# Reordering the head of an adaLN transformer block: far bias rows, transposes and transfer order

### Which function is being tuned?

```python
mod = (_silu(L0_c) @ L0_wmod).reshape(L0_c.shape[0], 6, 1, -1)
sa, ca, ga, sb, cb, gb = (mod[:, 0], mod[:, 1], mod[:, 2], mod[:, 3], mod[:, 4], mod[:, 5])
h = _layernorm(x, axis=-1) * (1 + ca) + sa
# attention, 16 heads of 64
q, k, v = shape(h @ Wq), shape(h @ Wk), shape(h @ Wv)
scores = jnp.einsum('bhqd,bhkd->bhqk', q, k)
position_bias = rel_emb[rp_bucket].transpose(2, 0, 1)[None]   # bucket of key position - query position
weights = jax.nn.softmax(scores + position_bias, axis=-1)
context = jnp.einsum('bhqk,bhkd->bhqd', weights, v)
x = x + ga * (context @ Wo)
h = _layernorm(x, axis=-1) * (1 + cb) + sb
# two routed experts (top 1) and a shared one, 128 -> 512 -> 128 with relu
x = x + gb * (routing_output + shared)
```

### Which lines change?

Far rows: the rows of all 16 heads went from SBUF to a scratch tensor in memory and from there into `op_b`. Now the rows of heads 0 and 1 are copied straight from `far_stage` to `op_b`; those of heads 2 to 15 still take the way through memory, later. Their constants are worked out on VectorE in fewer steps instead of on GpSimd. Relative positions: their matmuls and the exponential behind them stand ahead of the modulation and of the transposes. The transposes of both halves follow one another. Transfers: buckets come ahead of the first weights, key rows are split after 4 heads, and pair 0's v and o weights, pair 3's weights and the rest of `wmod` are requested later. In the first pair, the rest of projection (0, 1) goes ahead of a rough score.

```diff
-WARM_HEAD = (11, 3, 2, 2, 4, 3)
+WARM_HEAD = (8, 5, 2, 4, 5, 3)
...
-                    masks[p, part] = 1
+                    masks[p, part] = 1 - 2 * part
...
         @block.sync
...
             sp.dma_start(x[:, :].rearrange("p (t d) -> p t d", d=D), x_d).then_inc(x_in, 16)
+            sp.dma_start(buckets[:, :], consts["buckets"]).then_inc(buckets_in, 16)
             load_pair(0, 0, WV)
-            sp.dma_start(buckets[:, :], consts["buckets"]).then_inc(buckets_in, 16)
             sp.dma_start(indicator[:, :], consts["indicator"]).then_inc(indicator_in, 16)
             load_pair(1)
-            key_rows(1, 1 + FAR_ROWS, keyrows_in)
-            key_rows(0, 1, max_keys_in)
-            load_pair(0, WV)
+            key_rows(0, 1, slice(0, H), max_keys_in)
+            key_rows(1, 1 + FAR_ROWS, slice(0, FIRST_SLOTS), keyrows_in)
             load_pair(2)
-            load_pair(3)
-            sp.dma_start(wmod[:, 2 * D:], ins["wmod"][:, 2 * D:]).then_inc(wmod_rest_in, 16)
...
+            def far_rows_first(h):
+
+                o = cols_b(0, h)
+                sp.dma_start(op_b[FAR_ROW:B_ROWS, o:o + S],
+                             far_stage[h * FAR_ROWS:(h + 1) * FAR_ROWS, 0:S]).then_inc(far_in, 16)
+
+            sp.wait_ge(bias_row, 1)
+            sp.dma_start(bias_scratch, eb_row[:, :]).then_inc(bias_out, 16)
+            sp.wait_ge(far_step, 5)
+            far_rows_first(0)
+            far_rows_first(1)
+            sp.wait_ge(bias_out, 16)
+            biases_in(sp, 0)
             sp.wait_ge(qkv_hi, nth(0, 1))
             spread_a_hi(0, 0, first_spread)
-            sp.wait_ge(far_step, 8)
-            sp.dma_start(far_scratch.rearrange("(g p) c -> p g c", g=2),
-                         far_stage[:, :].rearrange("p (g c) -> p g c", g=2)).then_inc(far_out, 16)
-            sp.wait_ge(bias_row, 1)
-            sp.dma_start(bias_scratch, eb_row[:, :]).then_inc(bias_out, 16)
             spread_a_hi(0, 1, spread_a[0])
+            sp.dma_start(wmod[:, 2 * D:], ins["wmod"][:, 2 * D:]).then_inc(wmod_rest_in, 16)
             sp.wait_ge(*lo_part_done(0, 0))
             spread_a_lo(0, 0, first_spread)
-            sp.wait_ge(far_out, 16)
-            sp.dma_start(op_b[FAR_ROW:B_ROWS, :].rearrange("p (s c) -> p s c", c=2 * S)[:, :, 0:S],
-                         far_scratch.rearrange("(s p) c -> p s c", p=FAR_ROWS)).then_inc(far_in, 16)
             sp.wait_ge(*lo_part_done(0, 1))
             spread_b_parts(0, 0, first_spread)
             sp.wait_ge(first_mrow_done, 1)
             max_row_in(first_max_row, 0, 0).then_inc(first_mrow_in, 16)
-            sp.wait_ge(bias_out, 16)
-            biases_in(sp, 0)
             spread_a_lo(0, 1, spread_a[0])
             spread_b_parts(0, 1, spread_b[0])
+            sp.wait_ge(far_step, 6)
+            sp.dma_start(far_scratch.rearrange("(g p) c -> p g c", g=2),
+                         far_stage[:, :].rearrange("p (g c) -> p g c", g=2)).then_inc(far_out, 16)
+            load_pair(0, WV)
             max_rows_in(0)
             spread(1)
+            sp.wait_ge(far_out, 16)
+            sp.dma_start(op_b[FAR_ROW:B_ROWS, :].rearrange("p (s c) -> p s c", c=2 * S)[:, 2:H, 0:S],
+                         far_scratch.rearrange("(s p) c -> p s c", p=FAR_ROWS)[:, 2:H, :]).then_inc(far_in, 16)
+            load_pair(3)
+            key_rows(1, 1 + FAR_ROWS, slice(FIRST_SLOTS, H), keyrows_in)
             load_pair(4)
...
         @block.gpsimd
...
             pair_weights_lo(0, 0, WV)
-            pool.wait_ge(tables_in, 16)
-            far_constants()
+            pair_weights_lo(1)
             pair_weights_lo(0, WV)
-            pair_weights_lo(1)
             pair_weights_lo(2)
             lo_part(1, 1)
...
         @block.scalar
...
-                    if ph == 0 and half == 1:
-
-                        act.wait_ge(s["h32"], 1)
...
             qk_weights_hi(0)
+            act.wait_ge(rel_mm, 1)
+            act.activation(eb_row[:, :], WOUT[0:H, 0:OFFS], ACT.Exp).then_inc(bias_row, 1)
             act.wait_ge(mod_ready, 1)
             modulate_hi(0, 0, 1)
...
             pair_hi_part(0, 0)
             pair_hi_part(0, 1)
-            act.wait_ge(rel_mm, 1)
-            act.activation(eb_row[:, :], WOUT[0:H, 0:OFFS], ACT.Exp).then_inc(bias_row, 1)
             qk_weights_hi(1)
...
         @block.vector
...
-            normalise_rows(0, (0, 1))
+            normalise_rows(0)
             dve.wait_ge(mod_mm, 1)
             dve.tensor_copy(mod[:, 0:1], MOD_BANK[:, 0:1])
             dve.tensor_scalar(mod[:, 1:2], MOD_BANK[:, 1:2], 1.0, None, ALU.add)
             dve.drain().then_inc(mod_ready, 1)
-            normalise_rows(0, (2, 3))
-            modulated_rows(0, 0, 1)
+
+            both, rows = far[:, 0:2], far[:, 4:6]
             dve.wait_ge(far_mm, 1)
...
+            dve.reduce_sum(both, far_of[:, :].rearrange("p (g h) -> p g h", g=2), AXX).then_inc(far_step, 1)
+            dve.wait_ge(far_step, 2)
+            dve.tensor_copy(far_hi[:, :], both).then_inc(far_step, 1)
+            dve.wait_ge(far_step, 3)
+
+            dve.scalar_tensor_tensor(rows, far_hi[:, :], minus_lo, both, ALU.mult, ALU.add).then_inc(far_step, 1)
+
+            def far_rows(g):
+
                 dve.tensor_scalar(far_stage[:, g * S:g * S + S], indicator[:, :], far[:, 4 + g:5 + g], None,
                                   ALU.mult).then_inc(far_step, 1)
+
+            modulated_rows(0, 0, 1)
+            dve.wait_ge(far_step, 4)
+            dve.wait_ge(indicator_in, 16)
+            far_rows(0)
+            modulated_lo(0)
...
             first_tops(0)
+            far_rows(1)
             first_tops(1)
...
         @block.tensor
...
             keep_warm(PV, WARM_HEAD[1])
+            pe.wait_ge(buckets_in, 16)
+            pe.wait_ge(rel_step, 3)
+            pe.matmul(TURN[:, 0:H], select, rel[:, :], start=True, stop=True).then_inc(far_mm, 1)
+            pe.matmul(WOUT[0:H, 0:OFFS], rel[:, :], onehot, start=True, stop=True).then_inc(rel_mm, 1)
+            keep_warm(PV, WARM_HEAD[2])
             pe.wait_ge(wmod_in, 16)
             pe.wait_ge(silu, 4)
             modulation(0)
             modulation(1).then_inc(mod_mm, 1)
-            keep_warm(PV, WARM_HEAD[2])
-            pe.wait_ge(buckets_in, 16)
-            pe.wait_ge(rel_step, 3)
-            pe.matmul(TURN[:, 0:H], select, rel[:, :], start=True, stop=True).then_inc(far_mm, 1)
             turn_rows(0, 0)
+            turn_rows(0, 1)
             keep_warm(PV, WARM_HEAD[3])
-            turn_rows(0, 1)
-            pe.matmul(WOUT[0:H, 0:OFFS], rel[:, :], onehot, start=True, stop=True).then_inc(rel_mm, 1)
...
             project_rest(0, 0)
+            project_rest(0, 1)
             first_rough_scores(1, 0)
-            project_rest(0, 1)
...
             rough_scores(1, 0)
-            pe.wait_ge(bias_row, 1)
             rough_scores(1, 1)
             keep_warm(bank[0], WARM_HEAD[5])
             pe.wait_ge(keyrows_in, 16)
             pe.wait_ge(max_keys_in, 16)
-            pe.wait_ge(far_in, 16)
+            pe.wait_ge(far_in, 32)
```

More of the change, by code:

```diff
@@ L191, in adaln_program @@
         ident = tables[:, T_ID:T_ID + P]
-        part_hi, part_lo, head_is = tables[:, T_HI:T_HI + 1], tables[:, T_LO:T_LO + 1], tables[:, T_HEAD:T_HEAD + HALF]
+        minus_lo, head_is = tables[:, T_LO:T_LO + 1], tables[:, T_HEAD:T_HEAD + HALF]
         b1T, b2T, gateT = tables[:, T_B1:T_B1 + 12], tables[:, T_B2:T_B2 + 3], tables[:, T_GATE:T_GATE + 2]
@@ L367, in qk_hi @@
             return wqk_hi[:, o:o + count * P]
+        FIRST_SLOTS = 4
         def pair_loaded(n, part):
@@ L373, in pair_split @@
         def pair_split(n, part):
-            return w_lo_pool, 1 if n == 0 and part < WV else n + 2
+            return w_lo_pool, n + 1 + (n == 0 and part >= WV) * 2 + (n > 1)
         def biases_in(queue, n):
@@ L392, in load_pair, with key_rows @@
                 sp.dma_start(w_raw[:, cols], ins["w"][:, cols]).then_inc(*pair_loaded(n, end - P))
[L394 to L397, removed]
+            def key_rows(first, end, slots, signal):
+                sp.dma_start(op_b[M_ROW + first:M_ROW + end, :].rearrange("p (s c) -> p s c", c=2 * S)[:, slots, S:2 * S],
+                             consts["keyrows"][first:end, :].unsqueeze(1).to_broadcast(
+                                 [end - first, slots.stop - slots.start, S])).then_inc(signal, 16)
             sp.dma_start(x[:, :].rearrange("p (t d) -> p t d", d=D), x_d).then_inc(x_in, 16)
+            sp.dma_start(buckets[:, :], consts["buckets"]).then_inc(buckets_in, 16)
             load_pair(0, 0, WV)
-            sp.dma_start(buckets[:, :], consts["buckets"]).then_inc(buckets_in, 16)
             sp.dma_start(indicator[:, :], consts["indicator"]).then_inc(indicator_in, 16)
             load_pair(1)
-            key_rows(1, 1 + FAR_ROWS, keyrows_in)
-            key_rows(0, 1, max_keys_in)
-            load_pair(0, WV)
+            key_rows(0, 1, slice(0, H), max_keys_in)
```

(15 more changed lines are left out.)

### Where does the old version spend its time?

How to read it: one execution, slowest core, us unless ns; L and a number is a source line. 1 busy time by engine, 2 the same in 40 slices (tenths; PEclk the granted TensorE clock), 3 DMA queues, 4 the chain that set the end, 5 groups by cost and what they waited for, 6 DMA issues and landing times.

```text
span 144.9 us, 3506 instructions; the slowest of 8 cores (142.7 to 144.9 us)
## 1 busy us (share of the span) xinstructions
PE 132.4 (91%) x1328; PEld 72.4 (50%) x1331; DVE 122.4 (84%) x209; ACT 75.7 (52%) x149; POOL 99.6 (69%) x130
## 2 busy tenths in 40 slices
PE   6989999997979999999999899979599999999982
PEld 2433344372645647537457364556375894344430
DVE  1767979899999999999998999999995968796432
ACT  5136557847455564755945737737426511475530
POOL 1416055999999899999999999967927999000000
PEclk9999999999999999999999999999959999999999
DMA  4996899698028878595611840950000000000002
GB/s 117 192 199 216 172 199 210 140 270 191 19 49 174 199 182 180 117 223 117 155 44 43 175 98 1 204 106 1 0 5 0 0 5 0 0 0 2 5 0 72
DMA packets 11345, 14.78 MB, mean 102 GB/s; under 512 B 1408, under 2 KB 7968, under 8 KB 11328
## 3 DMA queue, kind: packets, MB, share of 16 engines
q1 hardware_dynamic: 11040, 14.33, 43.7%
q10 hardware_dynamic: 288, 0.23, 0.9%
HBM read 7.69 MB, written 0.55 MB: 57 GB/s over the span
## 4 chain that ended last, share of the span: by engine, by line
PE 53%; DVE 36%; issue 5%; ACT 3%; POOL 1%; DVEq 0%; ACTq 0%; POOLq 0%
DVE probs_lo L925 15%; DVE row_max L908 12%; PE twin L1068 5%; PE twin L1197 5%; PE twin L1208 5%; PE twin L1180 4%; PE twin L1291 3%; DVE v_lo L936 3%; PE twin L1241 2%; PE twin L1243 2%; PE twin L1242 2%; PE twin L1456 2%; PE twin L1442 2%; PE twin L1458 2%; PE twin L1445 2%
## 5 line engine op out<-in xcount | busy, mean ns | idle before, releaser
L561 POOL TENSOR_TENSOR probs<-probs,exp_bias 128x218 f32<-128x218 f32 (+1 forms) x62 | 43.1, 717 | 8.4 <-ACT probs L657 8.2
L657 ACT ACTIVATE probs<-twin 128x512 f32<-128x512 f32 x64 | 36.1, 595 | 13.2 <-PE twin L1208 12.7
L925 DVE TENSOR_TENSOR probs_lo<-probs 128x512 f16<-128x512 f32 x39 | 39.4, 1039 | 0.5 <-POOL probs L561 0.5
L908 DVE TENSOR_REDUCE row_max<-twin 128x2 f32<-128x1024 f32 x28 | 34.0, 1217 | 2.1 <-PE twin L1180 2.0
L566 POOL TENSOR_TENSOR probs_lo<-probs 128x512 f16<-128x512 f32 x25 | 33.5, 1359 | 0.1
L1241 PE MATMUL twin<-v_hi,probs 128*128 128x65 f16 x240 | 24.1, 196 | 2.9 <-DVE probs_lo L925 1.8
L1241 PEld LDWEIGHTS twin<-v_hi,probs 128*128 128x128 bf16 x240 | 22.3, 99 | 5.7 <-DVE probs_lo L925 3.1
L1197 PE MATMUL twin<-op_a 128*128 128x512 f16 x64 | 24.9, 389 | 0.0
L1208 PE MATMUL twin<-op_b 81*128 81x512 f16 x64 | 24.8, 388 | 0.0
L1243 PE MATMUL twin<-v_hi,probs_lo 128*128 128x65 f16 x240 | 24.1, 195 | 0.0
L1242 PE MATMUL twin<-v_lo,probs 128*128 128x64 f16 x240 | 24.1, 195 | 0.0
(11 more groups left out here) (161 smaller groups left out, 238.0 us busy)
## 6 DMA issues: line engine op xcount, KB each, us to landing
op_a<-parts SPq DMA_DIRECT2D x32, 128.0 KB, 2.6
exp_bias<-bias_scratch SPq DMA_DIRECT2D x8, 308.0 KB, 4.5
op_b<-parts SPq DMA_DIRECT2D x16, 128.0 KB, 2.9
w_raw<-in_w SPq DMA_DIRECT2D x7, 256.0 KB, 5.4
w_raw<-in_w SPq DMA_DIRECT2D x2, 768.0 KB, 7.0
x<-in_x SPq DMA_DIRECT2D x1, 256.0 KB, 3.3
w_raw<-in_w SPq DMA_DIRECT2D x2, 128.0 KB, 5.4
op_b<-const_keyrows SPq DMA_DIRECT2D x1, 256.0 KB, 7.5
```

The source lines that it names most:

```text
L561: pool.tensor_tensor(probs[:, o + q0:o + q1], probs[:, o + q0:o + q1], exp_bias[:, g2 - c0:g2 - c0 - (q1 - q0):-1], ALU.mult).then_inc(ban ...
L657: act.activation(probs[:, o:o + S], st_bank(kt)[:, :], ACT.Exp).then_inc(exp_done, 1)
L908: dve.reduce_max(row_max[:, t:t + TPB + 1:TPB], s_twin(n, t)[:, :].rearrange("p (h c) -> p h c", c=S), AXX).then_inc(top_done, 2)
L925: dve.tensor_tensor(probs_lo[:, o:o + S], probs[:, o:o + S], probs[:, o:o + S].bitcast(BF16)[:, 1:2 * S:2], ALU.subtract).then_inc(lo_dve, 1)
```

### What were the times without the change?

| what | value |
|---|---|
| time, median of 3 runs (lowest to highest) | 147.19 us (146.92 to 148.18) |
| the profiled execution's own time | 146.73 us |
| span of the slowest core in the profile | 144.9 us |
| spans of the 8 cores | 142.7 to 144.9 us |
| busy share: TensorE / VectorE / ScalarE / GpSimd | 91% / 84% / 52% / 69% |
| chain that ended last: TensorE / VectorE / issue / ScalarE | 53% / 36% / 5% / 3% |
| read from / written to memory | 7.69 MB / 0.55 MB |

### Faster or slower?

Run time went up by 6.3%.

| what | before | after |
|---|---|---|
| time, median (lowest to highest) | 147.53 us (146.92 to 148.18, 4 runs) | 156.89 us (156.33 to 157.02, 4 runs) |
| ratio to the kernel before, 95% interval | | 1.0627 (1.0569 to 1.0685) |
| spans of the 8 cores in the profile | 142.7 to 144.9 us | 152.2 to 155.2 us |
| mean granted TensorE clock of the cores | 0.988 to 1.000 | 0.939 to 0.962 |

The change made the kernel 9.4 us slower. In this and every later comparison ratios are of undisturbed executions alone, while the medians and ranges in the texts are of all of them, so the two can differ a little.

What follows compares the result with a forecast made beforehand. It took the head to be bound by transfers, with VectorE and GpSimd full afterwards. A stall of 3.2 us less 1.2 gave +2.0 us net: 149.2 us, range 145.9 to 151.6.

Steps and rivals of the forecast that it cites:

- the gain at the first scores: In the head: with less far-row traffic ahead, the first score matmul starts about 1.3 us earlier, at 19.4 us.
- ScalarE's stall for pair 3's weights: Before the first v cast: weights requested at 23.5 us land at 28 to 29, so ScalarE stands 3.2 us longer.
- The 1 us that I had taken off for an earlier head: On the SyncE queue: the stage ahead of pair 3's weight request comes perhaps 1 us earlier.
- The rival that thinner traffic lets these weights land by 25.3 us: Nothing stalls, the head's 1.3 to 1.5 us remain: 145.8 us; no own chance, faster by over 1% had 0.20.
- the forecast 1.1 us: On the SyncE queue: without waiting for the far rows' round trip, the first op_b transfer could start about 1.1 us earlier.
- The transposes and far constants about cancel: On VectorE in the head: the changed transposes and far constants about offset each other, no net time.
- GpSimd can be held as well: On GpSimd: pair 0's later v weights can hold it too; no size was given.
- About 1 us of the stall is absorbed: Behind ScalarE's stall: work finished meanwhile takes up about 1 us of it; the sum used 1.2 us.

### Why was the prediction wrong?

The prediction was 149.2 us, 145.9 to 151.6; the time is 156.89 us. The direction and one mechanism were right, the size was off by a factor of more than four (2.0 against 9.4 us). The step that failed is the gain at the first scores, "about 1.3 us earlier": they came 3.9 us later, as TensorE waited for the rest of the modulation weights, a late request that the prediction never priced. A second term, ScalarE's stall for pair 3's weights, was of the right kind and too small.

**The main cause.** Transfers that used to be requested among the first loads were moved behind others on the SyncE queue, and engines that work in program order met them before they had landed. Two such waits follow each other. TensorE stood 2.76 us for the rest of the modulation weights (requested at 14.46 us, 5.86 us to land), which moved the first scores from 20.71 to 24.61 us. ScalarE stood 4.35 us for the q and k weights of the fourth pair of heads, pair 3 (requested at 29.05 us, 5.77 us to land). Together with the half clock after the first wait they moved VectorE's `v_lo` (the low 16-bit part of v of the first pair of heads, which later work of VectorE stands behind) from 26.27 to 35.77 us, by 9.5 us, and the end by 9.4. With these two and pair 0's v and o weights requested early again, `v_lo` started at 26.28 us and the time was 151.54 us; its two fastest executions were 1.02 times the time of before, where the changed kernel is 1.063 times it. So about two thirds of the loss went with the three requests, and some 3 us arise behind that place. Moving only the first two late in the kernel before cost it 5.2 us (152.79 us).

**Pair 3's weights: right mechanism, size too small.** The prediction said ScalarE would stand until about 28.5 us, from a request at 23.5 us and 5.5 us to land. The duration was about right (5.77 us); the request came 5.5 us later than assumed. I took its time from where a neighbouring weight load stood in the kernel before, at 23.82 us, and did not carry through what holds the queue ahead of it. From 23.82 to 29.05 us it is 5.2 us: 3.5 us because pair 0's row maxima, behind the late modulation weights, were sent at 22.79 instead of 19.31 us, 1.1 us because one spread of pair 1 took the queue 1.73 us to issue, and 0.6 us for the far rows' copy. The 1 us that I had taken off for an earlier head did not come. The working has two slips besides: 23.5 + 5.5 is 29.0 and not 28.5 us, and "about 1 us" absorbed went into the sum as 1.2; they are worth 0.7 us together. The rival that thinner traffic lets these weights land by 25.3 us did not come true either: they landed at 34.82 us, after 5.77 us. With pair 3's weights alone requested early again the time fell by 3.9 us, to 153.02 us.

**"The first scores about 1.3 us earlier": the step that failed.** The diff moves the rest of the modulation weights (`wmod`) behind two spreads, and the prediction never priced it; it looked at the far rows alone. The modulation that needs it stands ahead of the first scores in TensorE's order and ran at 17.27 us in the kernel before, while 14.46 + 5.86 is 20.3. So the first scores came 3.9 us later. The 1.3 us were not there in any case: with the three weight requests early again the first score matmul started at 20.24 us in the mean of the 8 cores, 20.29 in the kernel before. Nor did the first `op_b` spread gain the forecast 1.1 us: it was issued at 15.79 instead of 16.18 us. TensorE reaches that place no sooner: on every core of these two kernels its last wait ahead of the modulation is for VectorE's row maxima of the first pair (0.24 us before, 0.31 or 0.32 us then). In the kernel before only two of the eight cores waited for a transfer at the first scores, for 0.69 and 0.35 us. "The transposes and far constants about cancel" held: with the three requests early the first projection starts at 9.7 to 10.8 us over the cores, 9.4 to 10.5 before, 0.2 us later in the mean.

**"GpSimd can be held as well": named and not counted.** GpSimd stood 9.83 us for pair 0's v weights. With `wmod` alone requested early again the first scores came at 19.73 us, and the time stayed at 157.22 us, since this wait then set the issue of pair 3's request. With pair 3's weights and `wmod` both early it was still 154.18 us.

**"About 1 us of the stall is absorbed": no.** VectorE and GpSimd are full behind the head, as the prediction said itself, and the 9.5 us by which `v_lo` was late on the slowest core arrived as 9.4 at the end (8.7 and 9.3 us in the mean of the cores).

**The clock, not in the sum.** TensorE's granted clock fell to 0.54 in the 4 us in which the first wait ended and was 0.61 in the next 4, and the first scores ran at 0.43 us each in place of 0.22. From the first scores to the projections of pair 2 the delay grew from 3.9 to 5.0 us (they start at 27.00 instead of 21.99 us, and VectorE's `row_max` beside them at 27.21 instead of 22.20). No run separates the clock from the waits that it follows. The two levels are those of the Trainium skill's page "TensorE: Matmul & The Clock Gate", part 1, which gives 426.7 ns start to start at 512 columns at 1.2 GHz and 215.7 ns at 2.4 GHz; this trace agrees, with 0.43 and 0.22 us.

**What is open.** With the three weight requests early some 3 us stayed (1.02 times the kernel before). With the key rows of heads 4 to 15 early too, the time was 1.0153 times that of the kernel before, 150.13 us, 2.3 us above the kernel before in its series. TensorE's wait for pair 1's row maxima is part of that: 2.1 to 3.5 us over the cores with the three requests early, 0.3 to 2.3 us with the key rows early as well, and in the kernel before 0.25 us on one core and nothing on the others. How much of the 2.3 us it carries, with the clock after it, is not shown. Moving the far rows' round trip ahead of pair 1's spreads (150.31 us) did not take the rest away, and neither did moving pair 0's bias transfer back behind the first maxima on top of it (150.74 us, with a wait of up to 4.0 us). I suspect the round trip, which the kernel before makes at 12 to 16 us and these start at 17 us or later; it was not put back there, so this is argued and not shown. The head's new order of matmuls and vector work is the rival, and no run put it back. One thing in the traces could count against it: on 3 of 64 cores traced with the new order TensorE's clock fell to about half from 8 us on, and the first projection came 1.4 to 2.1 us later than on any other core of the same kernel; it fell on none of the 16 cores traced with the old order, which are too few to tell the two apart.

### What carries over to other kernels?

For every request that a change moves later, write down its new issue time by walking the queue's own waits, add the landing time of that stretch, and compare with the place of its first reader in that reader's program order; a reader early in the order stops everything behind it, however little it needs the data for. Waits in series hide one another: a single undo can show nothing (157.22 us) although its wait is real, so undo them together and follow a marker instruction as well as the end. A load moved to a later stretch can cost more than it gives if small urgent transfers, such as row maxima, are issued behind it: here, with 192 KB of key rows requested early again, TensorE's wait for such a transfer fell from 2.1 to 3.5 us to 0.3 to 2.3 us, and the median time from 151.54 to 150.13 us, though single executions of the two overlap.

### What did the runs show of the hardware?

- A 1 KB transfer took 5.5 to 6.5 us to land when it was issued behind some 1.2 MB on the same queue (224 + 192 + 256 + 308 + 256 KB in 2.5 us, in the kernel with the three weight requests early). The Trainium skill, "DMA: Bandwidth & Descriptors", section "Two DMAs through the same engine are not ordered", says that descriptors of one queue on an engine start in order but are pipelined. Starts do not show in this trace; landings do, and they are not in the order of issue: on the slowest core the 1 KB, issued at 27.87 us, landed at 34.37 us, behind three of the five large transfers ahead of it and before the other two (34.8 and 35.9 us).
- Issuing can itself take long: in the changed kernel one `op_b` spread took the SyncE queue 1.73 us to issue, 0.60 us for its twin right behind it. What held it the trace does not show.
- TensorE's clock can fall early on a single core: in the kernel with key rows and far rows early too, one core's granted clock was 1.00 from 5 to 8 us and 0.51 from 8 to 11 us, although no wait of TensorE in the 3 us before was longer than 0.70 us; on the other seven it stayed at 1.00.
- The clock did not fall alike on every core for the same kind of wait. With the three weight requests early, the core that had waited 2.09 us for pair 1's row maxima kept a clock of 1.000 and a span of 144.6 us; one that had waited 2.56 us had 0.972 and 148.6 us, and took 0.58 and 0.61 us for the two groups of matmuls below. A third waited longer, 2.95 us, and had 0.988 and 145.9 us. The second core's clock dips once more near 120 us, so not all of the 4 us between them is this wait's. The slowest core sets the time:

```profile
33.30 0.38 PE L1209 MATMUL twin<-op_b 81*128 81x512 f16 x1 [2.09 <-DMA op_b<-max_row]
33.61 0.39 PE L1178 MATMUL twin<-parts 64*128 64x512 f16 x2
```

These are the rows of the core that kept its clock: the same matmuls, in 0.38 and 0.39 us.
